# Graph kernel: one plan for edges and rows, combining joined with the node tables, bf16 key parts, one gather per edge tile

### What does this kernel compute?

```python
h = jnp.maximum(_layernorm(x), 0.0)
# two attention layers, L0
rf = rel_emb[edge_type]
for l in range(2):
    xj = h[src]; xi = h[dst]
    z = leaky_relu(concat([xj, rf, xi]) @ A1_w[l] + A1_b[l], 0.2)
    e = z @ A2_w[l] + A2_b[l]
    alpha = segment_softmax(e, dst, n)
    gate = sigmoid(edge_conf * G_w[l] + G_b[l])
    msg = (alpha * gate)[:, None] * ((xj @ Wv_w[l] + Wv_b[l]) * rf)
    h = relu(segment_sum(msg, dst) + h @ W0_w[l] + W0_b[l])
x = x + h
h = jnp.maximum(_layernorm(x), 0.0)
# neighbour means, L1
neigh_mean = segment_sum(h[src], dst) / maximum(deg, 1.0)[:, None]
out = x + relu((h + neigh_mean) @ W + b)
```

### What does the change do?

The plan also makes a table of edge tiles and normalises the first rows inside its column loop; its index, destination and gate tables are laid out by partition. `combine` of the first layer, `relation_tables` and `node_tables` become one program, in which GpSimd and ScalarE share the splitting into bf16 parts and GpSimd clears `acc`. The key is stored as three bf16 parts, so a source row grows from 1,024 to 1,280 bytes, and the key is added for two steps at a time. The second combining is joined with the second normalisation, and the rows for the residual stay in SBUF. The neighbour sums gather each edge tile once into a ring of 128 slots and look up each step's slot; ScalarE counts the tiles that have landed. `finish` goes by chunks of seven blocks.

```diff
--- before.py
+++ after.py
+KEY_W = SPLITS * D // 2
+SRC_W = KEY_W + D
+SLOTS = 8
+RING = 128
+TILE_BATCHES = -(-EDGE_TILES // BATCH)
+SPREAD = BLOCKS - 1
...
+            for c in range(CHUNKS):
+                sp.wait_ge(tile_copied, c + 1)
+                sp.dma_start(C.tile_tab[:, c * bpc:(c + 1) * bpc, :],
+                             tile_col[:, c % 2, :].rearrange("p (b j) -> p b j", j=BATCH)).then_inc(tile_stored[c % 2], 16)
...
+                sp.dma_start(C.index_tab[:, bs, :], col_i[:, c % 2, :].rearrange("p (b j) -> p b j", j=BATCH)
+                             ).then_inc(done, 16)
+                sp.dma_start(C.dst_tab[:, bs, :], col_f[:, c % 2, :].rearrange("p (b j) -> p b j", j=BATCH)
+                             ).then_inc(done, 16)
+                sp.dma_start(C.gate_tab[:, :, bs, :], gf[:, c % 2, :, :].rearrange("p f (b j) -> p f b j", j=BATCH)
...
+            def normalise(r):
+                act.wait_ge(ready, r // 4 + 1)
+                for b in range(r * per, (r + 1) * per):
+                    row_out = act.activation(acc[:, b, 0:D], acc[:, b, 0:D], ACT.Relu, scale=rstd[:, b:b + 1],
+                                             bias=offset[:, b:b + 1])
+                row_out.then_inc(clipped, 1)
...
+                norm_part(c)
...
+            dve.tensor_scalar(blk_i[:, 3, :], now[:, 0, :], 1.0, None, ALU.add)
+            done(dve.tensor_copy(ring_i[:, 0, :], now[:, 0, :]))
+            done(dve.tensor_scalar(ring_i[:, 1, :], ring_i[:, 0, :], RING - 1, None, ALU.bitwise_and))
+            dve.tensor_scalar(blk_i[:, 2, :], ring_i[:, 1, :], float(AW), None, ALU.mult)
...
-def layer_norm(nc, C, tag, x, skip):
+def norm_rows(nc, C, tag, x, last):
...
+            for r in range(rounds):
+                pool.wait_ge(scaled, r + 1)
+                pool.wait_ge(own_in[r % 4], 16 * (r // 4 + 1))
+                a = acc[:, chunk(r), 0:D]
+                pool.tensor_tensor(a, a, own[:, r % 4, :, :], ALU.add).then_inc(added, 1)
...
+                if last:
                     dve.wait_ge(added, r + 1)
...
+                    s = skip[:, chunk(r), :]
+                    dve.scalar_tensor_tensor(out=s, in0=acc[:, chunk(r), 0:D], scalar=0.0, in1=s, op0=ALU.max,
+                                             op1=ALU.add).then_inc(joined, 1)
+                    dve.wait_ge(joined, r + 1)
...
-def relation_tables(nc, C, layer, rel_emb, a1w, a1b, a2w, a2b):
+def node_tables(nc, C, layer, rel_emb, a1w, a1b, a2w, a2b, wv, bv, w0, b0):
...
+            def split_rest(pair, i, at, end):
+
+                pool.wait_ge(key_high, pair + 1)
+                waits(pool, key_low, pair)
+                pool.tensor_tensor(key_rest[:, :, :], out[:, at:at + 2, KEY], key_part(at, 0), ALU.subtract
+                                   ).then_inc(key_left, 1)
+                pool.wait_ge(q_high, pair + 1)
+                waits(pool, q_low, pair)
+                pool.tensor_tensor(q_rest[:, :, :], out[:, at:at + 2, Q], C.node_q[:, bass.ds(i, 2), 0, :],
+                                   ALU.subtract).then_inc(q_left, 1)
+                pool.tensor_tensor(C.acc[:, bass.ds(i, 2), :], zeros[:, :, :], zeros[:, :, :], ALU.add)
+                pool.wait_ge(key_middle, pair + 1)
+                pool.tensor_tensor(key_part(at, 2), key_rest[:, :, :], key_part(at, 1), ALU.subtract
+                                   ).then_inc(key_low, 1)
+                pool.wait_ge(q_middle, pair + 1)
+                pool.tensor_tensor(C.node_q[:, bass.ds(i, 2), 2, :], q_rest[:, :, :],
+                                   C.node_q[:, bass.ds(i, 2), 1, :], ALU.subtract).then_inc(q_low, 1)
+
+            over_pairs(pool, split_rest)
...
+            def high(pair, i, at):
+                act.wait_ge(biased, i + 4)
+                act.activation(key_part(at, 0), out[:, at:at + 2, KEY], ACT.Copy).then_inc(key_high, 1)
+
+            def middle(pair, at):
+                act.wait_ge(key_left, pair + 1)
+                act.activation(key_part(at, 1), key_rest[:, :, :], ACT.Copy).then_inc(key_middle, 1)
...
+            def combine(b, at, first):
+
+                if not first:
+                    dve.wait_ge(staged, b - 3)
+                dve.scalar_tensor_tensor(out=mixed[:, at % 4, :],
+                                         in0=C.acc[:, bass.ds(b, 1), 0:D].rearrange("p a d -> p (a d)"),
+                                         scalar=inv[:, bass.ds(b, 1)], in1=was[:, at % SLOTS, :], op0=ALU.mult,
+                                         op1=ALU.add).then_inc(combined, 1)
...
-        got = K.sb("got", [P, GPB, GROUP, 2, D])
+        got = K.sb("got", [P, GPB, GROUP, SRC_W])
...
-                        for j in range(GROUP):
+                        for j in range(0, GROUP, 2):
+
                             pe.wait_ge(got_in[g * GROUP + j], k * 16 + 16)
-                            last_mm = pe.matmul(z_ps[g % 2][:, j, 0:D], C.ident[:, :], got[:, g, j, 0, :],
-                                                start=False, stop=True, skip_group_check=True)
+                            pe.wait_ge(got_in[g * GROUP + j + 1], k * 16 + 16)
+                            for s in range(SPLITS):
+                                last_mm = pe.matmul(z_ps[g % 2][:, j:j + 2, 0:D], C.ident_b[:, :],
+                                                    got[:, g, j:j + 2, s * D // 2:(s + 1) * D // 2].bitcast(BF16),
+                                                    start=False, stop=s == SPLITS - 1, skip_group_check=True)
...
-            dve.memset(C.acc[:, :, :], 0.0).then_inc(cleared, 1)
-            dve.wait_ge(cleared, 2)
+            dve.wait_ge(cleared, 1)
...
-def combine(nc, C, layer):
...
+def fetch_values(engine, tab, at, least, most):
+
+    _, vals = engine.bass.values_load_multi_w_load_instructions(
+        tab[0:1, at:at + GROUP], engines=[engine.engine], min_val=least, max_val=most,
+        skip_runtime_bounds_check_because="plan_steps makes them from tile numbers below EDGE_TILES")
+    return vals
...
-        got = K.sb("got", [P, GPB, GROUP, AW])
+        got = K.sb("got", [P, RING, AW])
...
+            def emit(k, i):
+                pool.wait_ge(index_in[i % 2], (k - i % 2) * 8 + 16)
                 for g in range(GPB):
-
-                    wait_alone(pool, pair_summed, k * (BATCH // 2) + (g * GROUP - BATCH + GROUP) // 2, passed)
+                    waits(pool, landed, k * BATCH + (g * GROUP + GROUP - BATCH))
+
+                    wait_alone(pool, pair_summed, k * (BATCH // 2) + (g * GROUP + GROUP + SPREAD + 1 - RING) // 2, passed)
                     for j in range(GROUP):
                         n = g * GROUP + j
                         pool.indirect_dma_start(
-                            got[:, g, j, 0:D], None, C.h_tab,
-                            bass.IndirectOffsetOnAxis(ap=index[:, par, n:n + 1], axis=0)).then_inc(got_in[n], 16)
-            batches(pool, emit)
+                            got[:, i * BATCH + n, 0:D], None, C.h_tab,
+                            bass.IndirectOffsetOnAxis(ap=index[:, i % 2, n:n + 1], axis=0)).then_inc(got_in[n], 16)
+            turn = RING // BATCH
+            for i in range(turn):
+                emit(i, i)
+            with pool.Fori(1, TILE_BATCHES // turn) as lap:
+                for i in range(turn):
+                    emit(lap * turn + i, i)
+            for k in range(TILE_BATCHES // turn * turn, TILE_BATCHES):
+                emit(k, k % turn)
...
+                for n in range(BATCH):
+
+                    act.wait_ge(got_in[n], k * 16 + 16)
+                    act.sem_inc(landed, 1)
+                if more:
+                    load_index(k + 2, par)
...
+                wait_alone(pe, tabs_in[par], k0 * 16 + 32, passed)
                 for g in range(GPB):
-                    pe.wait_ge(sel_ready, k * GPB + (g + 1))
+                    slot = fetch_values(pe, blk[:, par, 1, :], g * GROUP, 0, (RING - 1) * AW)
+                    last = g * GROUP + GROUP - 1
+                    need = pe.value_load(blk[0:1, par, 2, last:last + 1], min_val=1, max_val=EDGE_TILES)
+                    wait_alone(pe, sel_ready, k * GPB + (g + 1), passed)
+                    wait_alone(pe, landed, need, passed)
                     for j in range(GROUP):
                         n = g * GROUP + j
-                        pe.wait_ge(got_in[n], k * 16 + 16)
                         if j % 2 == 0:
                             waits(pe, step_added, k * BATCH + (n - 2))
-                        mm = pe.matmul(sum_ps[j // 2][:, j % 2, 0:AW], sel[:, g % 2, j, :], got[:, g, j, :],
-                                       start=True, stop=True)
+                        mm = pe.matmul(sum_ps[j // 2][:, j % 2, 0:AW], sel[:, g % 2, j, :],
+                                       ring[:, bass.ds(slot[j], AW)], start=True, stop=True)
                         if j % 2 == 1:
                             mm.then_inc(pair_summed, 1)
-            batches(pe, emit)
```

(253 more changed lines are left out.)

666 lines of the change are left out of this document (341 added, 325 removed).

### Where does the old version spend its time?

The page is one execution under the profiler, slowest core; times in us unless marked ns, Lnnn a source line. Parts: engine busy times, 40 slices in busy tenths (PEclk is TensorE's granted clock), DMA queues, the critical chain, the costliest instruction groups (busy, mean ns, idle before and its releaser), DMA issues. The chain is left out here.

```text
span 7604.8 us, 193645 instructions
## 1 busy us (share of the span) xinstructions
PE 5816.0 (76%) x46725; PEld 4891.0 (64%) x46725; DVE 4953.3 (65%) x19172; ACT 3888.9 (51%) x16071; POOL 4756.8 (63%) x5032
## 2 busy tenths in 40 slices
PE   1589999999999958999999999991455555555554
PEld 0278888888888827888888888881333333333332
DVE  3877878777877777787878787776333333333334
ACT  0368888888888835888888888883000000000002
POOL 0077676666676606777667677660677777777771
PEclk9999999999999979999999999995555555555556
DMA  5354444444444435444444444443211111111113
GB/s 127 97 156 150 146 146 149 149 147 145 149 149 148 131 114 155 150 147 146 149 149 148 145 150 149 148 146 102 78 53 53 53 53 53 53 53 53 53 53 110
DMA packets 650004, 895.06 MB, mean 118 GB/s; under 512 B 319407, under 2 KB 448343, under 8 KB 649943
## 3 DMA queue, kind: packets, MB, share of 16 engines
q0 software_dynamic: 214032, 548.99, 24.2%
q1 hardware_dynamic: 435911, 345.37, 15.4%
HBM read 824.77 MB, written 68.91 MB: 118 GB/s over the span
## 5 line engine op out<-in xcount | busy, mean ns | idle before, releaser
L930 POOL DMA_INDIRECT a_got<-source_tab,a_index x3328 | 3159.3, 949 | 1333.6 <-issue 947.6
L968 PE MATMUL a_z_ps<-rel_tabs,a_hot 128*128 128x256 bf16 x16640 | 2372.6, 273 | 58.5 <-DVE a_hot L1082 41.0
L1327 PE MATMUL s_sum_ps<-s_got,s_sel 128*128 128x129 f32 x3328 | 1148.8, 478 | 1117.6 <-DVE s_sel L1343 911.9
L1309 POOL DMA_INDIRECT s_got<-h_tab,s_index x1664 | 1579.2, 949 | 509.1 <-issue 495.6
L1327 PEld LDWEIGHTS s_sum_ps<-s_got,s_sel 128*128 128x128 f32 x3328 | 800.3, 318 | 1466.2 <-DVE acc L1353 705.5
L968 PEld LDWEIGHTS a_z_ps<-rel_tabs,a_hot 128*128 128x128 bf16 x16640 | 1457.4, 98 | 244.3 <-issue 70.1
L1353 DVE TENSOR_TENSOR acc<-acc,s_sum_ps 128x129 f32 x1664 | 482.3, 290 | 1324.4 <-PE s_sum_ps L1327 1205.4
L1102 DVE SCALAR_TENSOR_TENSOR acc<-acc,a_shrink,a_sum_ps 128x129 f32 x3328 | 1148.2, 345 | 182.8 <-PE a_sum_ps L951 22.5
L1110 DVE SCALAR_TENSOR_TENSOR a_unread<-a_z_ps,a_bend 128x128 bf16<-128x128 f32 x3328 | 813.4, 284 | 578.8 <-PE a_z_ps L977 574.6
L1057 ACT ACTIVATE a_unread<-a_z_ps 128x128 bf16<-128x128 f32 x3328 | 871.1, 267 | 581.5 <-PE a_z_ps L977 551.7
L1419 ACT ACTIVATE f_x_now<-acc 128x128 f32<-128x128 f32 x1 | 0.3, 309 | 2178.1 <-DVE acc L1444 2178.1
(11 more groups left out here) (195 smaller groups left out, 4244.3 us busy)
## 6 DMA issues: line engine op xcount, KB each, us to landing
a_row_sb<-row_tab SPq DMA_DIRECT2D x418, 512.0 KB
a_got<-source_tab,a_index POOLq DMA_INDIRECT x3328
s_got<-h_tab,s_index POOLq DMA_INDIRECT x1664, 2.5
source_tab<-n_out SPq DMA_DIRECT2D x196, 128.0 KB, 1.7
own_tab<-n_out SPq DMA_DIRECT2D x196, 64.0 KB, 1.5
m_own<-own_tab SPq DMA_DIRECT2D x28, 448.0 KB, 3.6
a_gate<-gate_tab SPq DMA_DIRECT2D x416, 8.0 KB
skip_tab<-l_other SPq DMA_DIRECT2D x1, 6272.0 KB, 23.6
```

What stands on the lines that cost most here:

```text
L930: pool.indirect_dma_start(got[:, g, j, :, :].rearrange("p f d -> p (f d)"), None, C.source_tab, bass.IndirectOffsetOnAxis(ap=index[:, par, ...
L968: pe.matmul(z_ps[g % 2][:, j, :], hot[:, g // 2, pack, g % 2 * GROUP + j, :], C.rel_tabs[:, n, :, :].rearrange("p f d -> p (f d)"), start= ...
L1309: pool.indirect_dma_start(got[:, g, j, 0:D], None, C.h_tab, bass.IndirectOffsetOnAxis(ap=index[:, par, n:n + 1], axis=0)).then_inc(got_in[ ...
L1327: mm = pe.matmul(sum_ps[j // 2][:, j % 2, 0:AW], sel[:, g % 2, j, :], got[:, g, j, :], start=True, stop=True)
```

### How long did it take before?

| | |
|---|---|
| median of 3 runs (lowest, highest) | 7610.72 us (7609.56, 7613.16) |
| the profiled execution, its span | 7606.68 us, 7604.8 us |
| PE busy, granted clock over the span | 5816.0 us (76%), 0.834 |
| DVE busy | 4953.3 us (65%) |
| ACT busy | 3888.9 us (51%) |
| GpSimd (POOL) busy | 4756.8 us (63%) |
| DMA moved | 895.06 MB |

### What was expected?

Each stage was priced by its own limit, mainly TensorE in attention and GpSimd in the neighbour sums. Savings of 180 + 120 + 75 + 85 + 50 + 45 = 555 us gave 7,055 us, between 6,930 and 7,190.

### What happened to the run time?

Run time went down by 4.6%.

| | before | after |
|---|---|---|
| median (lowest, highest), us | 7611.94 (7609.56, 7613.75) | 7260.54 (7256.88, 7267.19) |
| span of the profiled execution, us | 7604.8 | 7255.0 |
| PE busy | 5816.0 | 5402.6 |
| POOL busy | 4756.8 | 5162.6 |

The ratio is 0.954, with a 95% interval of 0.9523 to 0.9556: 351 us faster, where 555 were forecast. The time lies above the forecast range.

A forecast was written before the change was run, and what follows sets the result against it.

The forecast's parts named there:

- Attention gains 90 us a layer: Both attention layers: the bf16 key takes 0.064 us a step off TensorE, 106 us a layer; 90 taken, 180 in all.
- GpSimd's floor: Attention: GpSimd's gathers, 0.949 us plus issue, need 1.234 us a step and leave room below the old 1.350 us.
- The issue time of 0.285 us a gather: Attention: the part added to a gather's 0.949 us to reach 1.234 us a step, from 947.6 / 3328.
- The sums go by 1.255 us a gather: Neighbour sums: GpSimd sets the pace; 1,568 gathers in place of 1,664 save 120 us if TensorE stays behind GpSimd.
- Node tables stay with TensorE: Node tables: TensorE's 103.6 us of products and transposes set them, or GpSimd's five operations a pair; 50 us net saved.
- The first normalisation 75 us: First normalisation: it held 92 us by itself and goes into the plan's shadow, saving 75 us.
- the second 85: Second normalisation: it held 134 us and is joined with the combining, saving 85 us.
- the finish 45: Finish stage: pipelining by sevens saves 45 us.
- The way to the other side: Sums: serial TensorE chain, 6.6 us a group against 5.0, adds about 670 us, ending near 7,840; chance of slower 0.05.

### Why was the prediction right and wrong?

The direction was right and the size was not: 351 us of a forecast 555. The main cause of the gain that a run isolates is the key in three bf16 parts: with an fp32 key put back alone the kernel took 7400.4 us, 140 more than the changed kernel's 7260.5, and attention made 738 steps in 1000 us as before the change, in place of 761. The rest is read from the two traces by stage, and no run isolates it: joining the second normalisation with the combining gave 84 us, hiding the first one in the plan 66, the finish by chunks 58, the sums 49, and the tables took back 41. What is missing against the forecast lies in the tables (91 us), the sums (71) and attention (46).

- *Attention gains 90 us a layer, since GpSimd's gathers need only 1.234 us a step.* TensorE was relieved as said: the key went from 923.9 to 683.6 us, 0.072 us a step. The step that failed is GpSimd's floor. The 0.949 us of a gather held only at the old pace; it rose to 0.965 us with the change, and to 0.995 us when a third of the key's products was taken away too. The issue time of 0.285 us a gather was too low as well: the traces show 0.30 between two gathers. The kernel without that third got 47 us faster, where a kernel paced by TensorE should have got about 236 (3,328 steps of half a product, 0.071 us). So GpSimd takes over near 1.30 us a step: that kernel ran at 1.299 with no other wait, the changed one at 1.31, still in part held by TensorE, and a layer won 67 us.
- *The sums go by 1.255 us a gather, and 96 gathers fewer save 120 us.* The count was right, the price failed: a gather took 0.994 us in place of 0.949, and 49 us were saved. VectorE compares a row of numbers with the destinations, both from SBUF, and a gather that starts early in that operation ends 0.82 us after it, in place of 0.94 us after its own start. Before the change that was rare: between 5500 and 6900 us 35 of 1,117 gathers began during the operation. After the change 222 of 1,078 did, and 167 of these took over 1.0 us. That the two drift against each other, now that 1,664 steps go with 1,568 gathers, is my explanation; no run tests it. With that row read from PSUM the mean gather fell to 0.943 us and the kernel to 7186.5 us; 49 + 74 us is about the saving that was forecast. The Trainium skill, "SBUF — State Buffer", section "Who interferes with whom", says that VectorE with two SBUF inputs contends with a GpSimd instruction that reads SBUF, and that with at most one SBUF input outside the 2-port modes it does not. By that rule the PSUM operand frees the gathers, which read their indices from SBUF; 994 and 943 ns agree.
- *Node tables stay with TensorE, or with GpSimd at worst, and 50 us are won net.* This is the largest miss: 41 us were lost, because the splitting that GpSimd took over did not stay hidden behind TensorE. That GpSimd could become the limit was in the forecast, but not a ring of waits through GpSimd, VectorE and ScalarE with the same period, 3.19 us for a pair of blocks, where TensorE had been busy for about 2.7 before (130.8 us of products and transposes for 49 pairs). Taking the clearing of the sums from GpSimd left the first layer at 3.2 us; having VectorE cast the queries' middle part later, behind both bias additions, left it at 3.19; both together gave 2.92, and 7222.2 us. The tables with the first combining then take 350 us, as before the change: the two limits account for the 41 us that were lost, and the 50 that were to be won did not come. VectorE is slowed too: its cast takes 0.57 us beside GpSimd, where the kernel before needed 0.28. What holds the pair at 2.92 us was not tried; in its trace GpSimd's four operations take 2.56 us and the wait for VectorE's cast the other 0.36.
- *The first normalisation 75 us, the second 85, the finish 45.* Measured 66, 84 and 58.
- *The way to the other side, TensorE's register loads and counter waits as a chain in the sums, 6.6 us a group of four.* It did not come: TensorE waits 1,136 us for the count of landed tiles, and a group takes 4.9 us (2,048 us for 416).

### What carries over to other kernels?

Before work is given to an engine that looks free, ask what its partner's waits become: a busy engine and a ring of waits can have the same period, and then, as in the first layer's tables here, only removing both tells. A gather's price on GpSimd held only for the neighbours that it had; where VectorE's two-input operations work beside gathers, one operand in PSUM is worth a try: in the sums here it gave 74 us.

### What did the runs show of the hardware?

- The cost of a gather on GpSimd did not depend on the row: 947 to 949 ns at 512 and at 1,024 bytes, and 0.94 us undisturbed at 1,280 bytes, with 0.30 us of issue between two.
- In attention of the changed kernel, between 1000 and 2000 us, 111 of 760 gathers took over 1.0 us. 65 of them began while VectorE's one-hot operation ran (128x1024 bf16, one SBUF tensor) and 40 during a subtraction of two SBUF tensors, and they ended 0.82 us after it. So the two-input form seems not to be the only one that holds them. No run took these operations away.
- A 128x256 subtraction takes GpSimd 0.67 us where VectorE took 0.42, a 128x896 addition 1.93 where VectorE took 1.09: 1.6 and 1.8 times. The Trainium skill, "GPSIMD Engine Reference", section "Elementwise — side-by-side cycle accounting", has 1.96 times at 2,048 elements; the runs here show less at 256 and 896.
